# Weight pieces moved to other phases of the layer-0 attention, half of the first transposes issued a block later, stores in four groups

### What does this kernel compute?

```python
def _L0_xattn_ref(text, features, Wq, bq, Wk, bk):
    Q = jnp.einsum('btx,dx->btd', text, Wq) + bq
    K = jnp.einsum('bpx,dx->bpd', features, Wk) + bk
    scores = jnp.einsum('btd,bpd->btp', Q, K) * scale
    attn = jax.nn.softmax(scores, axis=-1)
    return jnp.einsum('btp,bpd->btd', attn, features)
...
x = x + _L0_xattn_ref(_layernorm(x, axis=-1), ctx_4096, L0_xattn_Wq, L0_xattn_bq, L0_xattn_Wk, L0_xattn_bk)
x = x + _L0_ffn_ref(_layernorm(x, axis=-1), L0_ffn_w_up, L0_ffn_w_down)
x = x + _L1_xattn_ref(_layernorm(x, axis=-1), ctx_4096, L1_xattn_Wq, L1_xattn_Wk, L1_xattn_Wv, L1_xattn_Wo)
x = x + _L1_ffn_ref(_layernorm(x, axis=-1), L1_ffn_base_W, L1_ffn_gate_W, L1_ffn_lora_A, L1_ffn_lora_B)
```

### Which lines change?

- The preparation issues the transposes of tiles 0 to 7 only; those of tiles 8 to 12 are issued at the start of the attention block.
- The normalised tokens of batch 0 are computed at the end of the preparation, not at the start of the attention block, and the splits of the third weight come ahead of those of context tiles 8 to 12.
- TensorE begins a batch with the first key bank of heads 0 and 1, then the token transposes; the second key bank comes ahead of queries 0 and 1, the third ahead of queries 2 and 3.
- The 16 pieces sit at keys (0 to 3), at the probabilities of the first token tile (4 to 7) and of the second (8 to 11), and behind them (12 to 15); none is left at the values.
- Values are stored in four groups of tiles (4, 4, 4, 1) instead of two (8, 5).

```diff
@@ prepare, SyncE
-            for kt in range(KT0):
+            for kt in range(CUT_TILES[2][0]):
                 turn_context(sp, M, 0, kt)
@@ prepare, ScalarE (VectorE alike, with normalised_tokens(nc, K, M, 0) at its end)
             context_hi(1)
+            weight_hi(2)
             context_hi(2)
             context_hi(3)
-            weight_hi(2)
             weight_hi(3)
@@ attention0
-        p_order = [("k", 0, 0), ("k", 1, 0), ("q", 0), ("q", 1), ("k", 0, 1), ("k", 1, 1), ("q", 2), ("q", 3)]
-        p_order += [("k", 0, 2), ("k", 1, 2), ("c", 0), ("k", 0, 3), ("k", 1, 3)]
+        p_order = [("k", 0, 0), ("k", 1, 0), ("k", 0, 1), ("k", 1, 1), ("q", 0), ("q", 1), ("k", 0, 2), ("k", 1, 2)]
+        p_order += [("q", 2), ("q", 3), ("c", 0), ("k", 0, 3), ("k", 1, 3)]
-        VPARTS = [(0, 8), (8, KT0)]
+        VPARTS = [(0, 4), (4, 8), (8, KT0 - 1), (KT0 - 1, KT0)]
@@ attention0, SyncE
             def batch(b):
+                if b == 0:
+                    for n in range(CUT_TILES[2][0], KT0):
+                        turn_context(sp, M, 0, n)
...
                 for kt in range(KT0):
-                    if kt == VPARTS[0][1] + 2:
-                        value_stores(b, 0, *VPARTS[0])
+                    if kt in (5, 9):
+                        value_stores(b, kt // 9, *VPARTS[kt // 9])
                     if b < NB - 1:
 
                         sp.wait_ge(p_ready, p_at(b, "v", kt))
                         turn_context(sp, M, b + 1, kt)
-                value_stores(b, 1, *VPARTS[1])
+                value_stores(b, 2, *VPARTS[2])
+                value_stores(b, 3, *VPARTS[3])
@@ attention0, ScalarE (VectorE has the same order of pieces)
             def batch(b, more):
                 load_piece(b, 0)
+                keys_hi(b, 0, (0,))
+                keys_hi(b, 1, (0,))
                 for q in range(QT):
...
+                keys_hi(b, 2, (2, 3))
+                for g in range(NG):
+                    weights_hi(b, 4 + g)
+                    probs_hi(b, 0, (g,))
+                keys_hi(b, 3, (0,))
+                exps(b, 1, (0, 1))
+                keys_hi(b, 3, (1,))
+                exps(b, 1, (2, 3))
+                keys_hi(b, 3, (2, 3))
+                for g in range(NG):
+                    weights_hi(b, 8 + g)
+                    probs_hi(b, 1, (g,))
+                for i in range(12, NP):
+                    weights_hi(b, i)
+                store_piece(b, NP - 1)
...
                 for kt in range(KT0):
                     act.wait_ge(p_ready, p_at(b, "v", kt))
...
-                    weights_hi(b, kt + NP - KT0)
-                store_piece(b, NP - 1)
@@ attention0, VectorE
+                for g in range(NG):
+                    weights_lo(b, 8 + g)
+                    probs_lo(b, 1, (g,))
                 magnitudes(b, 1)
-                probs_lo(b, 1)
-                weights_lo(b, 2)
+                weights_lo(b, 12)
+                weights_lo(b, 13)
                 attended(b, 0)
                 row_sum(b, 1, chain)
+                weights_lo(b, 14)
+                weights_lo(b, 15)
                 attended(b, 1)
@@ attention0, TensorE
             with pe.Fori(0, NB) as b:
+                keys(b, 0, (0,))
+                keys(b, 1, (0,))
                 for q in range(QT):
                     pe.wait_ge(xln_ready, b * QT + q + 1)
...
-                keys(b, 0, (0,))
-                keys(b, 1, (0,))
+                keys(b, 0, (1,))
+                keys(b, 1, (1,))
...
                 query(b, 0)
                 query(b, 1)
-                keys(b, 0, (1,))
-                keys(b, 1, (1,))
+                keys(b, 0, (2,))
+                keys(b, 1, (2,))
                 query(b, 2)
                 query(b, 3)
-                keys(b, 0, (2,))
-                keys(b, 1, (2,))
```

More of the change, by code:

```diff
@@ L136, in build @@
                 "turned": [a.enter_context(nc.semaphore(f"ctx_turned{j}")) for j in range(len(CUT0))],
+                "xln": a.enter_context(nc.sbuf_tensor("xln0", [128, QT, D], fp32)),
+                "xln_ready": a.enter_context(nc.semaphore("xln_ready")),
                 "nat_hi": a.enter_context(nc.semaphore("nat_hi")),
@@ L171, in turn_context, with normalised_tokens @@
                            ).then_inc(M["turned"][kt // 4], 16)
+def normalised_tokens(nc, K, M, b):
+    mv, _, yh = M["stats"]
+    for q in range(QT):
+        nc.vector.tensor_scalar(M["xln"][:, q, :], K["x"][:, bass.ds(b * QT + q, 1), :].rearrange("p a d -> p (a d)"),
+                                mv[:, bass.ds(b * QT + q, 1), 0:1].rearrange("p a c -> p (a c)"),
+                                yh[:, 2, bass.ds(b * QT + q, 1)], ALU.subtract, ALU.mult).then_inc(M["xln_ready"], 1)
 def natural_hi(nc, M, kt):
@@ L284, in _ @@
             layer_norm_stats(nc, dve, Chain(dve, s_ch), K, M["stats"], s_var, s_pow, range(NT))
+            weight_lo(2)
             context_lo(2)
             context_lo(3)
-            weight_lo(2)
+            normalised_tokens(nc, K, M, 0)
             f0 = SQ / math.sqrt(D)
@@ L329, in sem @@
             return c.enter_context(nc.semaphore("a_" + name))
-        nat, ctT = M["nat"], M["ctT"]
+        nat, ctT, xln, xln_ready = M["nat"], M["ctT"], M["xln"], M["xln_ready"]
         prob = sb("prob0", [128, NC], fp32)
@@ L335, in attention0 @@
         vst = sb("v_stage", [128, KVH, KT0, 2, HD], fp16)
-        xln = sb("xln0", [128, QT, D], fp32)
         xT = sb("xT0", [128, 2, DC, NTOK], fp16)
@@ L372, in attention0 @@
         p_ready, p_hi, p_free = sem("p_ready"), sem("p_hi"), [sem(f"p_free{i}") for i in range(2)]
-        xln_ready, chain_s = sem("xln_ready"), sem("chain")
+        chain_s = sem("chain")
         q_hi, q_lo = sem("q_hi"), sem("q_lo")
@@ L435, in batch @@
                         turn_context(sp, M, b + 1, kt)
-                value_stores(b, 1, *VPARTS[1])
+                value_stores(b, 2, *VPARTS[2])
+                value_stores(b, 3, *VPARTS[3])
             def value_stores(b, k, t0, t1):
-                sp.wait_ge(v_staged, b * 2 + k + 1)
+                sp.wait_ge(v_staged, b * len(VPARTS) + k + 1)
                 for h in range(KVH):
@@ L447, in _ @@
                 sp.wait_ge(s, 16 * (2 * NB + 1))
-            sp.wait_ge(v_stored, 32 * KVH * (NB + 1))
+            sp.wait_ge(v_stored, 64 * KVH * (NB + 1))
             for s in w_stored:
@@ L462, in _ @@
                 act.sem_inc(s, 16)
-            act.sem_inc(v_stored, 32 * KVH)
+            act.sem_inc(v_stored, 64 * KVH)
             for s in w_stored:
@@ L503, in keys_hi @@
                                          scale=1.0 / SW).then_inc(p_hi, 1)
[L505 to L510, removed]
             def probs_hi(b, q, groups=range(NG)):
@@ L539, in batch @@
                                          scale=SX).then_inc(t_hi, 1)
[L540 to L549, removed]
-                weights_hi(b, 0)
[L551 to L555, removed]
-                weights_hi(b, 2)
-                act.wait_ge(v_stored, 32 * KVH * (b + 1))
+                keys_hi(b, 0, (1,))
+                keys_hi(b, 1, (1,))
+                weights_hi(b, 0)
+                for i in range(DC):
+                    query(b, i)
+                    query_hi(b, i)
+                    if i == 1:
+                        keys_hi(b, 0, (2,))
+                        keys_hi(b, 1, (2,))
+                        weights_hi(b, 1)
+                keys_hi(b, 0, (3,))
+                keys_hi(b, 1, (3,))
+                weights_hi(b, 2)
+                weights_hi(b, 3)
+                keys_hi(b, 2, (0,))
+                exps(b, 0, (0, 1))
+                keys_hi(b, 2, (1,))
+                exps(b, 0, (2, 3))
+                keys_hi(b, 2, (2, 3))
[13 more added lines that the diff above has]
+                store_piece(b, NP - 1)
+                act.wait_ge(v_stored, 64 * KVH * (b + 1))
                 for kt in range(KT0):
@@ L640, in attended @@
                 row_moments(nc, K, b * QT + q)
[L642 to L648, removed]
             def query_lo(b, i):
@@ L655, in batch @@
                 chain = Chain(dve, chain_s, b * CH)
+                keys_lo(b, 0, (0,))
+                keys_lo(b, 1, (0,))
                 for q in range(QT):
@@ L660, in batch @@
                        xT[:, 0, :, q * 128:(q + 1) * 128], t_free[n % 2])
[L661 to L667, removed]
+                keys_lo(b, 0, (1,))
+                keys_lo(b, 1, (1,))
+                weights_lo(b, 0)
+                for i in range(DC):
+                    query_lo(b, i)
+                    if i == 1:
+                        keys_lo(b, 0, (2,))
+                        keys_lo(b, 1, (2,))
+                        weights_lo(b, 1)
                 n = pj["c", 0]
@@ L674, in batch @@
                 keys_lo(b, 1, (3,))
-                weights_lo(b, 0)
+                weights_lo(b, 2)
+                weights_lo(b, 3)
                 bias(b, 0, 2, chain)
```

(11 more changed lines are left out.)

### What did one profiled run look like?

How to read it: one execution, slowest core, us unless ns; L and a number is a source line. 1 busy time by engine, 2 the same in 40 slices (tenths; PEclk the granted TensorE clock), 3 DMA queues, 4 the chain that set the end, 5 groups by cost and what they waited for, 6 DMA issues and landing times. The chain is left out here.

```text
span 2458.9 us, 41427 instructions
## 1 busy us (share of the span) xinstructions
PE 2255.6 (92%) x15240; PEld 1460.0 (59%) x15248; DVE 1776.8 (72%) x2743; ACT 1365.2 (56%) x2091; POOL 10.6 (0%) x20
## 2 busy tenths in 40 slices
PE   4998989984769999999999999999999999999978
PEld 3544444442336776766667666666766666776655
DVE  4353636346858888888788888778878778888866
ACT  3343434333437666666566666666666656666642
POOL 0000000000000000000000000000000000000000
PEclk7999999995989999999999999999999999999999
DMA  7366666554039999899999999999999998999981
GB/s 223 117 177 212 170 218 165 170 180 162 0 104 187 168 169 186 150 191 195 193 179 158 183 170 191 203 162 191 163 164 178 193 204 156 186 170 168 162 144 38
DMA packets 1131011, 411.96 MB, mean 168 GB/s; under 512 B 1076050, under 2 KB 1076050, under 8 KB 1130322
## 3 DMA queue, kind: packets, MB, share of 16 engines
q1 hardware_dynamic: 1109250, 371.78, 76.3%
q10 hardware_dynamic: 21584, 37.76, 5.1%
HBM read 98.52 MB, written 45.63 MB: 59 GB/s over the span
## 5 line engine op out<-in xcount | busy, mean ns | idle before, releaser
L1296 ACT ACTIVATE weights<-ps,row_max 128x1024 f32<-128x1024 f32 (+1 forms) x512 | 524.9, 1030 | 417.4 <-DVE row_max L1367 417.4
L1365 DVE TENSOR_REDUCE row_max<-ps 128x1 f32<-128x1024 f32 (+1 forms) x512 | 552.2, 1120 | 214.9 <-PE ps L59 214.8
L1346 DVE SCALAR_TENSOR_TENSOR weights<-weights,row_sum 128x1857 f16<-128x1857 f32 x256 | 550.0, 2148 | 31.1 <-ACT weights L1302 31.1
L1302 ACT ACTIVATE weights<-weights,row_sum 128x1857 f16<-128x1857 f32 x256 | 472.9, 1847 | 132.4 <-DMA weightsT<-weights 85.7
L57 PE MATMUL ps<-weightsT,values 128*128 128x256 f16 (+1 forms) x1920 | 523.6, 273 | 2.1 <-issue 2.0
L58 PE MATMUL ps<-weightsT,values 128*128 128x256 f16 (+1 forms) x1920 | 523.1, 272 | 0.7 <-issue 0.7
L59 PE MATMUL ps<-weightsT,values 128*128 128x256 f16 (+1 forms) x1920 | 523.3, 273 | 0.0
L57 PE MATMUL ps<-keys,qT 128*128 128x512 f16 (+1 forms) x1024 | 372.8, 364 | 34.4 <-ACT weights L1296 26.1
L58 PE MATMUL ps<-keys,qT 128*128 128x512 f16 (+1 forms) x1024 | 371.5, 363 | 0.0
L59 PE MATMUL ps<-keys,qT 128*128 128x512 f16 (+1 forms) x1024 | 370.8, 362 | 0.0
L57 PEld LDWEIGHTS ps<-weightsT,values 128*128 128x128 f16 (+1 forms) x1920 | 187.6, 98 | 28.7 <-issue 3.3
(11 more groups left out here) (271 smaller groups left out, 3038.3 us busy)
## 6 DMA issues: line engine op xcount, KB each, us to landing
values<-v_scr SPq DMA_DIRECT2D x16, 832.0 KB, 5.9
k_scr<-k_stage SPq DMA_DIRECT2D x16, 801.0 KB, 5.2
keys<-k_scr SPq DMA_DIRECT2D x16, 801.0 KB, 6.3
ctx_raw<-in_ctx_dram SPq DMA_DIRECT2D x12, 1024.0 KB, 10.1
wp_raw<-in_L_xattn_Wq_dram ACTq DMA_DIRECT2D x32, 256.0 KB, 3.0
wq_scr<-wp_spl ACTq DMA_DIRECT2D x32, 256.0 KB, 2.1
wp_raw<-in_L_xattn_Wo_dram ACTq DMA_DIRECT2D x32, 256.0 KB, 3.6
wo_scr<-wp_spl ACTq DMA_DIRECT2D x32, 256.0 KB, 3.4
```

The source lines that it names most:

```text
L1296: nc.scalar.activation(sc[:, q, o:o + w], scores_half(f), ACT.Exp, bias=mx[:, q, 2:3], scale=1.0 / (SQ * SX), accum_out=rs[:, q, f:f + 1]) ...
L1302: nc.scalar.activation(hl[:, q, 0, 0:NK], sc[:, q, :], ACT.Copy, scale=rs[:, q, 3:4]).then_inc(h_done, 1)
L1346: nc.vector.scalar_tensor_tensor(dst, src, scale, hi, ALU.mult, ALU.subtract).then_inc(done, 1)
L1365: last = nc.vector.reduce_max(mx[:, q, f:f + 1], scores_half(f), AX.X)
```

### How fast was the old version?

| what | value |
|---|---|
| time, median of 3 runs (lowest, highest) | 2463.78 us (2458.89, 2466.14) |
| profiled execution's own time, and its span | 2460.68 us, 2458.9 us |
| TensorE matmul, busy | 2255.6 us (92%) |
| VectorE, ScalarE, busy | 1776.8 us (72%), 1365.2 us (56%) |
| TensorE busy in 40 to 60 us | 1.03 us |
| TensorE busy in 140 to 182 us (values of batch 0) | 38.69 of 42 us, DMA 82% busy |
| TensorE busy in 182 to 220 us (start of batch 1) | 31.94 of 38 us, DMA 86% busy |
| TensorE busy in 514 to 548 us (values of batch 3) | 32.50 of 34 us |
| four value stores of batch 0, issue on SyncE's queue | 3.12 us (first group), 2.26 us (second) |

### What was predicted before the run?

TensorE was taken to bound the layer-0 attention except where it waits. The terms -10 + 3 + 4 - 3 gave -6 us, or -13 if attends and boundaries cost nothing; -9 was taken: 2455 us, range 2445 to 2464.

### Faster or slower?

The edit cost 0.84% of the run time.

| | time, us (median, lowest to highest) | ratio to the kernel before (95% interval) |
|---|---|---|
| before | 2461.57 (2458.89 to 2466.14) | |
| after | 2482.76 (2479.84 to 2485.09) | 1.0084 (1.0063 to 1.0104) |

The change made the kernel 21 us slower. TensorE's products are the same; the page of the profile after shows them busy for 16.4 us longer than before (2272.0 against 2255.6) in a span 24.4 us longer.

The account below looks back on a forecast made before the run.

Parts of the forecast that it names:

- its own sum of 6 us gained: Layer-0 attention: start -10, boundaries +3, attends +4, end -3, together -6 us; -9 was taken as likeliest.
- The start gains 10 us: Start of the attention block: TensorE begins with key products at about 49.8 us instead of transposes at 59.6; gain 10 us.
- The pieces among keys and probabilities cost 1 us a batch, 4 in all: Attends: twelve pieces a batch now sit between evictions that had few; charged 1 us a batch, 4 in all.
- The chain of transposes stays and holds the gain at the values: Between batches: SyncE's transpose chain stays, so the 11.3 us of waits for values' evictions mostly become longer transpose waits.
- a loss of 1 us at each of the three boundaries: Between batches: quieter DMA saves perhaps 3 us, stores return 2 or 3, two queries (2.6 us) move behind; 1 us lost each.
- The end gains 3 us: End: last values run without pieces (about 1.5 us of idle) and the last stores are small; 3 us gained together.
- The way to slower that was named, 2479 us: Pieces 12 to 15 hold the attended products' second bank 4 us a batch, boundaries lose 4 us each; slower given 0.07.

### Why was the prediction wrong?

The prediction was 2455 us (2445 to 2464), faster, which was 3 us more optimistic than its own sum of 6 us gained; the kernel takes 2482.8 us, slower. The main cause is the new place of the weight pieces. Moved alone in the kernel before they made it 25.5 us slower (2488.0 us), and with the pieces alone put back where they were the changed kernel took 21.7 us less (2461.1 us). Most of that hangs on how the pieces are loaded: left in the new place but with four buffers, and each load issued three pieces ahead, they let the kernel take 2463.9 us, 18.9 us less; in its profile 15.4 us of that lie in the first attention, the rest in the part that the change doesn't touch.

- **The start gains 10 us: right.** The first scores product came at 76.4 instead of 86.4 us, and the start's change alone brought the kernel to 2451.6 us, 11.0 us faster.
- **The pieces among keys and probabilities cost 1 us a batch, 4 in all: this is the step that failed.** The stretch from the first scores to the first values of a batch grew by 25.7 us in four batches. The charge of 1 us a batch had no row behind it, and it left out three things. First, ScalarE takes its jobs in the program's order, so an eviction waits behind the landing of a piece: ScalarE stood 76.4 us at such landings between 40 and 575 us, against 42.1 before. The Wq1 pieces, which are now loaded while keys are stored, landed in 4.8 us (median) instead of 3.0, the Wo1 pieces in 2.8 instead of 3.6. The Trainium skill, DMA: Bandwidth & Descriptors, "Issuing engines are not separate DMA queues", says that DMAs run on the same 16 engines whichever engine issued them; the trace agrees, with a piece whose load was issued on ScalarE's queue at 77.30 us, between two key stores issued on SyncE's at 76.18 and 78.00: it landed only 7.9 us later, and ScalarE stood 6.03 us for it. Second, even without those waits (four buffers, loads three ahead) these stretches stayed 17.7 us longer than with the pieces at the values; issues, splits and VectorE's half lie there between evictions of a ring of two banks, and no run says which of them costs what. Third, TensorE paid some waits twice: behind a 2.0 us wait of batch 0 the granted clock was 0.55 for the next 3.5 us, and 7.7 of the 25.7 us were slower products, nearly all in the first two batches.
- **The chain of transposes stays and holds the gain at the values: right in mechanism, wrong in size.** The values' evictions no longer hold TensorE (11.3 us before), and the wait for transposes went from 8.2 to 27.3 us. I took a loss of 1 us at each of the three boundaries (from the first values product to the next batch's first scores); it was 9.1 us together. In the chain itself, quieter DMA and the second group of stores should nearly cancel, and did: 0.8 us were saved in three boundaries. The cost is behind the chain: the two queries left there took their 2.65 us each time, and in two of the three boundaries the granted clock behind the last wait was 0.56 and 0.57. The queries had been named with 2.6 us, but beside 3 us saved and 2 or 3 lost they make 1.6 to 2.6 us a boundary, not 1. Leaving the queries where they were would hardly have helped: with the old order and the old stores put back the boundaries took 214.5 us instead of 215.6. The waits for transposes were shorter there (18.3 us instead of 27.3), but TensorE waited 5.8 us for the splits of the transposed tokens, and behind the wait that ended at 204.71 us the granted clock was 0.50 for 3.5 us. In kernels with the pieces at the values, the stores in four groups cost 8.1 us and the new order 1.3, the latter within the noise.
- **The end gains 3 us: right where it acts, for one of its two reasons.** From the last batch's first values product to the load of the feed-forward weights the kernel took 42.3 us instead of 45.7. With the pieces alone moved it took 40.9, with the small stores but the pieces at the values 45.5, so it is the pieces' leaving that gives it. The profile gives as much back in the feed-forward and second attention, which the change doesn't touch and where other profiles of this study differ as much.
- **The way to slower that was named, 2479 us, came within 4 us of the result, by luck and with half of its mechanism.** Pieces 12 to 15 did hold a bank of the attended products, but for 5.4 us in all, in three batches, and not 4 us in each; the larger part came earlier, at the keys of head 3 and at the probabilities.

Taken one after the other, the start gave -11.0 us, the stores in four groups on top of it +8.1, the new order on top of that +1.3 (within the noise) and the pieces on top of all +21.7. These are steps of one path, so that they sum to the whole (+20.1 us; +21.2 against its own set of runs of the kernel before) proves nothing about each. The price of a part depends on the others: the pieces cost 25.5 us in the kernel before and 27.9 on top of the start alone (2479.5 less 2451.6 us), and order and stores together cost 9.4 us with the pieces at the values and 3.2 with the pieces moved.

### What carries over to other kernels?

Work that has slack on average has no slack in an in-order queue: before moving a load, split and store between two evictions, compare its whole cycle, with the landing and the handshake to the other engine, with the time that the ring of banks gives at that place, and issue the loads further ahead, which alone was worth 18.9 us here. Where a later wait (here transposes that start 21 us into the values) sets the end of a stretch, relief ahead of it only lengthens that wait, so move the start of the chain first. And a change of four parts can hide a good one: the start alone was worth 11 us.

### What did the runs show of the hardware?

A wait of 2.0 us was enough to cost clock in some places: in the changed kernel (126.7 to 128.7 us) the granted clock stayed at 1.00 within the wait and was 0.55 in the 3.5 us behind it. A wait of the same length at the same place of batch 2, at 397.12 us, was followed by 1.00. In the kernel before, a wait of 3.2 us (at 199 us) was followed by 1.00 and one of 3.1 us (at 323 us) by 0.66, as these windows of before show (length; busy time of TensorE, its weight loads, VectorE, ScalarE and GpSimd; then the granted clock, DMA share and GB/s); so the length of the wait alone doesn't decide.

```profile
199.00:202.30 3.30, 0.11 (x2) 0.03 (x2) 0.76 (x2) 1.08 (x3) 0.00 (x0) 1.00 0.42 85
202.30:205.00 2.70, 2.70 (x13) 1.27 (x14) 0.00 (x0) 0.00 (x0) 0.00 (x0) 1.00 0.59 144
...
323.00:326.10 3.10, 0.03 (x1) 0.00 (x0) 0.76 (x2) 1.08 (x3) 0.00 (x0) 1.00 0.43 86
326.10:329.50 3.40, 3.39 (x11) 1.39 (x12) 0.00 (x0) 0.00 (x0) 0.00 (x0) 0.66 0.67 191
```
